# A deformable convolution's second image: taps 7 and 8 moved from the one-pixel table to the two-pixel table

**Profile.** The page is one execution under the profiler, slowest core; times in us unless marked ns, Lnnn a source line. Parts: engine busy times, 40 slices in busy tenths (PEclk is TensorE's granted clock), DMA queues, the critical chain, the costliest instruction groups (busy, mean ns, idle before and its releaser), DMA issues.

```text
span 2366.4 us, 29897 instructions
## 1 busy us (share of the span) xinstructions
PE 2247.3 (95%) x10252; PEld 1860.5 (79%) x10252; DVE 1573.4 (66%) x3177; ACT 1249.3 (53%) x2432; POOL 761.0 (32%) x706
## 2 busy tenths in 40 slices
PE   8999999999969999999999999999999999999970
PEld 6888887887858788888888888888888878887750
DVE  4213225657678888898889888988893324557855
ACT  6444444353455665566556656565553324446745
POOL 0100012323314555564467666766560000000000
PEclk9999999999989999999999999999999999999985
DMA  9998989999999898998899899989993111118869
GB/s 306 315 314 277 315 289 377 370 402 378 364 374 328 312 348 313 344 342 314 314 329 337 304 340 319 345 304 339 327 337 118 43 67 54 54 48 274 323 228 389
DMA packets 299040, 684.76 MB, mean 289 GB/s; under 512 B 28136, under 2 KB 102632, under 8 KB 292744
## 3 DMA queue, kind: packets, MB, share of 16 engines
q0 software_dynamic: 88048, 322.81, 38.5%
q1 hardware_dynamic: 175848, 266.26, 31.6%
q10 hardware_dynamic: 34992, 93.78, 10.6%
HBM read 443.86 MB, written 238.88 MB: 289 GB/s over the span
## 4 chain that ended last, share of the span: by engine, by line
PE 82%; DVE 7%; DMA 6%; issue 2%; SPq 1%; ACT 1%; POOL 1%; DVEq 0%; ACTq 0%; POOLq 0%
PE bank L197 22%; PE bank L199 22%; PE bank L198 22%; PE bank L1481 4%; PE bank L1483 4%; PE bank L1482 4%; DVE z L1425 3%; PE bank L1499 2%; DMA xs<-x 2%; DMA g<-vwide,tbl 2%; DVE a L1055 1%; DMA vwide<-vb 1%; DVE zst L1390 1%; PE bank L1525 1%; POOL g L643 1%
## 5 line engine op out<-in xcount | busy, mean ns | idle before, releaser
L643 POOL DMA_INDIRECT g<-vwide,tbl x512 | 578.7, 1130 | 636.8 <-DVE a L1039 328.9
L197 PE MATMUL bank<-x1h,wlh 128*128 128x512 f32 x1536 | 604.6, 394 | 8.4 <-DVE x1l L1314 8.4
L199 PE MATMUL bank<-x1h,wll 128*128 128x512 f32 x1536 | 601.2, 391 | 0.0
L198 PE MATMUL bank<-x1l,wlh 128*128 128x512 f32 x1536 | 600.5, 391 | 0.0
L670 ACT ACTIVATE g<-g,tbl 128x256 f32<-128x256 f32 x1008 | 426.9, 498 | 248.5 <-DMA g<-vwide,tbl 157.0
L1055 DVE SCALAR_TENSOR_TENSOR a<-g,tbl,a 128x256 f32<-128x256 f32 x1224 | 526.6, 476 | 36.9 <-DMA g<-vwide,tbl 35.8
L197 PEld LDWEIGHTS bank<-x1h,wlh 128*128 128x128 f32 x1536 | 289.6, 189 | 69.0 <-issue 8.5
L199 PEld LDWEIGHTS bank<-x1h,wll 128*128 128x128 f32 x1536 | 289.3, 188 | 62.7
L198 PEld LDWEIGHTS bank<-x1l,wlh 128*128 128x128 f32 x1536 | 289.8, 189 | 61.1
L754 ACT ACTIVATE vb<-bank 128x512 f32<-128x512 f32 (+1 forms) x320 | 174.3, 554 | 205.3 <-PE bank L1483 169.4
L1481 PE MATMUL bank<-w2h,o1h 128*128 128x512 f32 (+1 forms) x640 | 238.9, 373 | 3.5 <-ACT vb L754 3.5
(11 more groups left out here) (150 smaller groups left out, 3280.8 us busy)
## 6 DMA issues: line engine op xcount, KB each, us to landing
vwide<-vb SPq DMA_DIRECT2D x256, 256.0 KB, 5.1
vwide<-vb SPq DMA_DIRECT2D x112, 512.0 KB, 4.4
xf<-in_x SPq DMA_DIRECT2D x32, 1024.0 KB, 7.6
x<-xf ACTq DMA_DIRECT2D x32, 1024.0 KB, 6.9
out<-z SPq DMA_DIRECT2D x128, 256.0 KB, 5.0
xin<-in_x ACTq DMA_DIRECT2D x54, 512.0 KB, 5.2
t<-ts ACTq DMA_DIRECT2D x64, 256.0 KB, 6.2
tb<-t POOLq DMA_DIRECT2D x16, 1024.0 KB, 5.3
```

Of the source, the lines that this page charges most:

```text
L197: nc.tensor.matmul(out, wh, xh, start=first, stop=False)
L198: nc.tensor.matmul(out, wh, xl, start=False, stop=False)
L199: return nc.tensor.matmul(out, wl, xh, start=False, stop=last)
L643: pool.indirect_dma_start(slot[:].rearrange("p a c -> p (a c)"), None, d["vwide"][img], bass.IndirectOffsetOnAxis(ap=at[:, i, tap(u), 0:1] ...
```

**Old kernel.**

- time, median of 3 runs: 2361.67 us (2358.32 to 2365.49)
- profiled execution, its own time: 2368.2 us
- its span: 2366.4 us
- PE busy: 2247.3 us (95%)
- VectorE busy: 1573.4 us (66%)
- ScalarE busy: 1249.3 us (53%)
- GpSimd busy: 761.0 us (32%)
- chain that ended last, by engine: PE 82%, DVE 7%, DMA 6%, issue 2%
- moved by DMA: 684.76 MB, mean 289 GB/s

**Computes.**

```python
# layer 0
out = relu(bn(conv1x1(x, w1)))                 # 1024 -> 256 channels
offset = conv3x3(out, w_off, b_off)            # 18 channels: dy, dx of nine taps
py = gh + kdy + off[:, :, 0]; px = gw + kdx + off[:, :, 1]
y0, x0 = floor(py), floor(px); wy1, wx1 = py - y0, px - x0
sampled = gather(y0i, x0i)         * ((1 - wy1) * (1 - wx1)) \
        + gather(y0i, x0i + 1)     * ((1 - wy1) * wx1) \
        + gather(y0i + 1, x0i)     * (wy1 * (1 - wx1)) \
        + gather(y0i + 1, x0i + 1) * (wy1 * wx1)       # zero outside the image
out = einsum('bckhw,ock->bohw', sampled, w2)   # 256 -> 256
x1 = relu(bn(conv1x1(relu(bn(out)), w3)) + x)  # 256 -> 1024
# layer 1
t, p, g = Wt @ x1, Wp @ x1, Wg @ x1            # 1024 -> 512 each
y = sum_k alpha_k**2 * sum(p**k * g) * t**k    # k = 0, 1, 2, the sums over an image
z = Wz @ y                                     # 512 -> 1024
return (z - mean(z)) * rsqrt(var(z) + 1e-5) * gn_w + gn_b + x1
```

**Patch.** Taps 7 and 8 of the second image go to `vwide` as well, so that no `vone` table is left. With it, the stores of these two taps write each product twice; group 3 of a quad (taps 6 and 7) has three stores in place of five, and group 4 (tap 8) three in place of two; every unit has one gather for each group of 128 pixels; the eight VectorE instructions that work out the places in `vone`, in each of the second image's two halves, are gone, and so are the three zero paddings of `vone`; the corners of all units come in one order. The constants of the table places follow from the same tuple.

```diff
-WIDE = (TAPS, 7)
+WIDE = (TAPS, TAPS)
```

**After the run.** Slower: a run takes 0.59% more time than it did.

With the change the kernel takes 2379.83 us (median, 2376.65 to 2384.33) beside 2367.38 us for the kernel before measured with it: 1.0059 times as long, 95% interval 1.0045 to 1.0073. It is slower by 0.6%, some 12 to 14 us.

What follows compares the result with a forecast made beforehand. It took PE as the limit in the projections and full DMA engines in the second image's stores, though not a hard bound everywhere. 10 us for bytes less about 1 us gave +9 us: 2371 us, range 2358 to 2386 us.

Steps and rivals of the forecast that it cites:

- The gathers of the projections: Second image's gathers, from 1180 us: 128 become 64, freeing about 73 us of GpSimd, none on the path, counted as nothing.
- The bytes: Second image's stores, about 375 to 700 us: 8.4 MB more take 22 us of all DMA engines, 10 us on the path.
- Three waits of PE: In the stores' stretch, PE already waits for a partial sum (9.6 us), next layer's input (8.4) and an evicted buffer (3.5).
- The 1 us taken off: One store issue fewer in each quad and some sixteen small VectorE instructions fewer save about 1 us on the path.
- The way to the other side: Chunks' loop end: SyncE issuing stores one after the other binds, not bytes; fewer issues give about 2357 us.

**Why the prediction was right on the sign and the place, and somewhat small on the size.**

**The main cause.** The change writes 8.4 MB more to the second image's tables, between 375 and 700 us, where the DMA engines are full, and that alone is its cost. With those bytes added to the kernel before, as two more stores a quad to a table that nothing reads, it took 2377.67 us, 1.0064 of the kernel before; the whole change took 1.0059. With the gather side of the change alone (one gather for each group of 128 pixels, the stores as before, so that taps 7 and 8 read the products of taps 5 and 6) it took 1.0002, with two more but tiny stores a quad 0.9999, and with the same 8.4 MB stored in the first image's chunks 1.0005, none of which differs measurably from 1.

**The gathers of the projections were counted as nothing: right.** GpSimd's busy time fell by 82 us (761.0 to 678.9), and PE is busy for 200.00 of 200 us between 1300 and 1500 us before and after. With the gather side alone the kernel took 2366.36 us beside 2365.49 us. An engine at 128.97 of 200 us, beside a PE that is never idle, has nothing to give there.

**The bytes were put at 22 us of DMA time, of which 10 us would reach the path: right in the mechanism, too small in the size.** The forecast was +9 us with all terms, and 12 to 14 us were measured (12.45 us between the medians; 0.0059 of 2367.38 us is 14 us). The time forecast, 2371 us, was counted from 2361.67 us, and the kernel before took 2367.38 us when it was measured with the change, so 5.7 us of the distance to 2379.83 us have nothing to do with the change. How far a full stretch still takes more can be read from the rates. The stretch from 340 to 700 us, in two rows, before and after:

```profile
340.00:640.00 300.00, 289.53 (x1425) 245.84 (x1424) 187.37 (x438) 129.81 (x221) 97.02 (x80) 0.97 1.01 370
640.00:700.00 60.00, 43.45 (x213) 36.26 (x211) 41.79 (x93) 28.47 (x51) 6.17 (x7) 0.88 1.04 391
```

```profile
340.00:640.00 300.00, 285.46 (x1407) 241.87 (x1406) 184.29 (x426) 126.10 (x218) 92.97 (x78) 0.97 1.03 385
640.00:700.00 60.00, 47.88 (x231) 39.84 (x229) 37.88 (x83) 26.96 (x49) 7.91 (x9) 0.91 1.04 396
```

Before, 300 us at 370 GB/s and 60 us at 391 are 134.5 MB; after, at 385 and 396, 139.3 MB. So by this estimate 4.8 of the 8.4 MB fitted into the same 360 us, and 3.6 MB were left over, which at 396 GB/s take 9 us. It is rough, for it rests on one execution of each kernel: three other kernels whose time did not change moved 134.8 to 135.8 MB there, and a fourth, with the next load issued earlier, in which PE came to the same work 10 us earlier, moved 138.9 MB. Firmer is the next load behind the stores on SyncE's queue. It is issued 9.7 us later (702.58 in place of 692.89 us), and 8.9 us later (701.75 us) with the bytes alone. That is the size of the 10 us forecast, but no row gave the fraction of the 22 us that was taken, so that it comes so near is in part luck.

What the term lacks is the few us that come behind this load. PE starts the projections' first transposition 9.1 us later and goes on after its wait at 811 us, for the low half of the second convolution's output, 9.8 us later (821.25 in place of 811.41 us). At 861 us it is 11.5 us behind, and 11.4 us at the last transposition. In the final stage this becomes 13.5 us, and the spans end 12.9 us apart. The step between 811 and 861 us goes with the clock. PE had waited there for 1.5 us before the change and 1.8 us with it. Then it ran at a granted clock of 1.00 before, and at 0.64 with the change, where eight matmuls came every 0.43 in place of 0.23 us, at the lower of the two levels, 1.2 in place of 2.4 GHz:

```profile
811.40:816.00 4.60, 4.59 (x20) 3.81 (x21) 4.56 (x12) 1.95 (x5) 3.53 (x4) 1.00 0.79 252
```

```profile
821.20:826.00 4.80, 4.75 (x14) 3.75 (x15) 4.76 (x12) 1.86 (x5) 3.73 (x4) 0.64 0.85 280
```

Matmuls every 0.43 us follow this wait as well in the kernel with the bytes in the first image's chunks, whose time did not move, so this step is not clearly the change's. In the final stage PE's waits for the low half of its input grew from 2.6 to 4.7 us, and they were 5.3 us in the kernel with the tiny stores, whose time did not move either. Where the few us beyond the 9 to 10 come from thus stays open.

**Three waits of PE were named as the way to the path; only one of them grew clearly.** The wait for the partial sum went from 9.6 to 13.7 us. That for the evicted buffer went from 3.5 to 4.7 us, but it was 0.6 us with the bytes alone and between 0.7 and 4.0 us in four kernels without them, so this shows nothing. That for the next layer's input fell from 8.4 to 7.0 us. Another, which was not named, for the first convolution's input, rose from 3.1 to 5.9 us. And these waits are where PE meets the lateness, not what causes it. With the partial sums loaded earlier (in the kernel after at 678.30 in place of 702.58 us), PE no longer waited for them and the time stayed (1.0007 before the change, 1.0069 with it): PE then waited 9.3 and 13.6 us for the low half of the next activations. With the change, the chain of waits leads from there through gathers and ScalarE to the last stores; before it, through a gather to loads of weights that took 12.10 and 7.21 us. All of these are transfers on the same full DMA engines.

**The 1 us taken off for one store issue less in each quad and sixteen VectorE instructions less was not seen.** VectorE's busy time fell by 3.5 us (1573.4 to 1569.9), but the gather side alone, which has those instructions out, took 1.0002 with an interval of 0.9984 to 1.002. That is 4 to 5 us to each side, too wide to show 1 us. One store fewer was not tried by itself; two more tiny ones left the time as it was.

**The way to the other side, that the loop's end is held by the number of stores, is refuted.** The change has one store fewer in each quad and took longer. Two more stores a quad, of 8 KB each, left the time of the kernel before at 0.9999 (0.9986 to 1.0011). SyncE did issue stores at some 1.2 us each at the end, but the issues of the 8 KB stores took 1.71 and 1.07 us as well, and what stood behind them on the queue was not later for it.

**What to carry to other kernels.**

Cost bytes by the stretch in which they are moved: 8.4 MB cost nothing at a DMA share of 0.89 and some 12 to 14 us at 1.01 to 1.05, and the gathers that they simplified were behind a PE that had no idle time. Where an engine waits at one instruction for a full resource, taking that wait away proves little; the next instruction that hangs on the same resource may end at the same time, so undo the load on the resource before naming the wait. To tell bytes, issues and consumers apart, add each to the old kernel by itself, with stores that nothing reads.

**What the runs showed of the hardware that I had not expected.**

A DMA share of 1.01 over a long stretch did not mean that the DMA engines had no room. From 340 to 640 us they moved 370 GB/s at 1.01, and with more to do 385 GB/s at 1.03. The mean hides pieces of two kinds. From 500 to 620 us, before and then after the change:

```profile
500.00:560.00 60.00, 56.93 (x289) 48.48 (x288) 39.69 (x87) 23.41 (x38) 21.67 (x17) 0.97 1.05 402
560.00:620.00 60.00, 58.15 (x275) 49.03 (x274) 37.44 (x102) 25.44 (x47) 16.89 (x15) 0.94 0.96 347
```

```profile
500.00:560.00 60.00, 54.26 (x281) 45.96 (x280) 36.43 (x86) 20.93 (x37) 17.43 (x15) 1.00 1.05 403
560.00:620.00 60.00, 57.12 (x260) 47.69 (x261) 38.17 (x93) 24.06 (x43) 17.91 (x14) 0.92 1.05 391
```

Where they moved 402 GB/s they moved no more with the change, and PE was busy for 54.26 in place of 56.93 us. Where they moved 347 GB/s they went up to 391, and in the three kernels with the additional bytes that rate was 389 to 391 GB/s, in the five without them 346 to 372. The 20 us from 700 us on, with the change, stood at 403 GB/s too.

The Trainium skill, DMA: Bandwidth & Descriptors, section "Where 436 GB/s comes from", gives about 358 GB/s, half of the 716 GB/s of a memory stack that two cores share, as what binds transfers between device memory and SBUF, and 435 GB/s as the ceiling of the fabric. Here, with one core at work, the first did not bind: 385 GB/s were held over 300 us and 403 over 60 us. The second was not reached.
